# A two-layer attention and feed-forward network: first attention with query blocks made by DMA and banded relative products, feed-forward part that keeps its gate

## The edit

- The table entries beyond distance 64 are folded into the biases of K and V, for the upper and the lower half of the keys; only a band of at most 136 keys is left for the relative products, and the relative values use 64 by 64 products.
- The 8 queries of a group are neighbours. DMA writes the queries straight into zeroed tiles in block-diagonal form, with the three fp16 passes of the scores stacked on 96 rows, so that one matmul of 32 columns by head pairs does them. GpSimd makes no blocks; it takes over the scaling from ScalarE.
- Loads of a sequence are issued when the scores two sequences earlier are done, the first one during the projections. The heads are summed and multiplied by W_fc within the rounds; the merge stage is gone.
- The feed-forward part computes the gate once and ScalarE keeps it in SBUF; the product of gate and sigmoid goes to GpSimd, and the maxima of up are taken while the gate is processed.

```diff
-                def q_blocks(it, n):
-                    bb, c, buf = n // NC % 2, n % NC, n % 2
-                    if c == 0:
-                        pool.wait_ge(in_loaded[bb], 16 * in_dmas * (it + n // NB2 + 1))
-                    pool.wait_ge(s_ps, it * NB2 + n + 1)
-                    for i in (HI, LO):
-                        for hh in range(2):
-                            out_ = t["qd"][buf][i][:, hh * 256:(hh + 1) * 256].rearrange("p (g h i) -> p g h i", g=GC, h=8)
-                            src = t["q"][bb][:, hh, :, i].rearrange("p (i g) -> p g i", g=GN)[:, GC * c:GC * (c + 1), :]
-                            nc.gpsimd.tensor_tensor(
-                                out_, src.unsqueeze(2).broadcast_to((P, GC, 8, IN)),
-                                block[:, :].unsqueeze(1).unsqueeze(3).broadcast_to((P, GC, 8, IN)), ALU.mult)
-                        out_ = t["qd2"][buf][i][:, :].rearrange("p (g h i) -> p g h i", g=GC, h=H)
-                        src = t["q2"][bb][:, :, GC * c:GC * (c + 1), i].rearrange("p h g -> p g h")
-                        ins = nc.gpsimd.tensor_tensor(
-                            out_, src.unsqueeze(3).broadcast_to((P, GC, H, IN)),
-                            block[:, :].unsqueeze(1).unsqueeze(1).broadcast_to((P, GC, H, IN)), ALU.mult)
-                    ins.then_inc(qd_ready, 1)
...
+                done = in_loaded[bb]
+                for k, (pq, pk) in enumerate(SPLIT):
+                    for e in range(2):
+                        rows = slice((2 * k + e) * DH, (2 * k + e + 1) * DH)
+                        sp.dma_start(t["q"][bb][rows, e:NPAIR * 4:4, :], q_t[pq][:, b, e]).then_inc(done, 16)
+                    rows = slice(2 * k * DH, 2 * (k + 1) * DH)
+                    sp.dma_start(t["k"][bb][rows, :, :], k_t[pk][:, b]).then_inc(done, 16)
+                for part in (HI, LO):
+                    for i in range(IN):
+                        sp.dma_start(t["q2"][bb][part][i * DH:(i + 1) * DH, :, i, :], q2_t[part][:, b, :, i, :]
+                                     ).then_inc(done, 16)
+                sp.dma_start(t["v"][bb][:, :, :], v_t[:, b]).then_inc(done, 16)
...
+                        sp.wait_ge(s_ps, it * NB2 + NC * (bb + 1) + 2)
+                        sp.wait_ge(v_padded, it * 2 + bb + 1)
+                        load(sp, t, (it * 2 + bb + 2) % B, bb)
                         sp.wait_ge(x_out, it * NB2 + NC * (bb + 1) + 1)
-                        if relative:
-                            sp.dma_start(h_t[:, it * 2 + bb], t["h"][bb][:, :, :]).then_inc(h_stored[bb], 16)
-                            for r in range(IN):
-                                sp.dma_start(r_t[:, it * 2 + bb, :, IN - 1 - r, :],
-                                             t["r"][bb][r * DH:(r + 1) * DH, :, :]).then_inc(h_stored[bb], 16)
-
-
-                        load((it * 2 + bb + 2) % B, bb)
+                        for r in range(IN):
+                            sp.dma_start(r_by_i[:, it * 2 + bb, :, IN - 1 - r, :], t["r"][bb][r * DH:(r + 1) * DH, :, :]
+                                         ).then_inc(r_stored[bb], 16)
+                        sp.wait_ge(r_stored[bb], it * 16 * IN + 16 * IN)
+                        sp.dma_start(t["rt"][bb][:, :, :, :].rearrange("p t i g -> p t (i g)"), r_t[:, it * 2 + bb]
+                                     ).then_inc(r_loaded[bb], 16)
...
+                    for pp in range(2):
+                        for g in range(GC):
+                            for j in range(4):
+                                slot = 8 * j + 2 * pp
+                                by_row = t["q"][bb][:, slot:slot + 4, :].rearrange("p h (i g) -> p (h i) g", g=GN)
+                                nc.tensor.matmul(
+                                    psum[32 * j:32 * j + 32, buf * 2 + g // 2, (g % 2) * S:(g % 2 + 1) * S],
+                                    by_row[:, :, GC * c + g],
+                                    t["k"][bb][:, 2 * j + pp, :], start=(g % 2 == 0 and pp == 0), stop=False,
+                                    tile_position=(0, 32 * j), skip_group_check=True)
                     for g in range(GC):
-                        s_g = psum[:, buf * 2 + g // 2, (g % 2) * S:(g % 2 + 1) * S]
-                        if relative:
-                            off = GN - 1 - (GC * c + g)
-                            for k, (pq, pk) in enumerate(SPLIT):
-                                nc.tensor.matmul(s_g, t["qd2"][buf][pq][:, g * P:(g + 1) * P],
-                                                 tables["kw"][pk][:, off:off + S], start=(g % 2 == 0 and k == 0),
-                                                 stop=False, skip_group_check=True)
-                        else:
-                            ins = nc.tensor.matmul(s_g, t["q"][bb][:, c, g // 2, (g % 2) * P:(g % 2 + 1) * P],
-                                                   t["k"][bb][:, c, :], start=True, stop=True)
-                    if relative:
-                        for pq, pk in SPLIT:
-                            for g in range(GC):
-                                for hh in range(2):
-                                    ins = nc.tensor.matmul(
-                                        psum[hh * 64:(hh + 1) * 64, buf * 2 + g // 2, (g % 2) * S:(g % 2 + 1) * S],
-                                        t["qd"][buf][pq][:, hh * 256 + g * 64:hh * 256 + (g + 1) * 64],
-                                        t["k"][bb][pk][:, hh, :], start=False, stop=True, skip_group_check=True)
+                        q_0 = (GC * c + g) * IN
+                        first, last = max(q_0 - K, 0), min(q_0 + IN + K, S)
+                        for half, (k_0, k_1) in enumerate(((first if q_0 < S - K else P, P),
+                                                           (P, last if q_0 >= K else P))):
+                            if q_0 >= S - K and half == 1:
+                                k_1 = S
+                            if k_0 >= k_1:
+                                continue
+                            off = (GN - 1) * IN - q_0 + k_0
+                            for pq, pk in SPLIT:
+                                ins = nc.tensor.matmul(
+                                    psum[:, buf * 2 + g // 2, (g % 2) * S + k_0:(g % 2) * S + k_1],
+                                    t["q2"][bb][pq][:, :, :, GC * c + g].rearrange("p h i -> p (h i)"),
+                                    tables["kw"][half][pk][:, off:off + k_1 - k_0], start=False, stop=True,
+                                    skip_group_check=True)
                     ins.then_inc(s_ps, 1)
...
+                                                     start=(kt == 0 and k == 0), stop=(kt == 1 and k == 2),
+                                                     tile_position=(0, 32 * j), skip_group_check=True)
+                    for g in range(GC):
+                        q_0 = (GC * c + g) * IN
+                        halves = [kt for kt in range(2) if (kt == 0 and q_0 < S - K) or (kt == 1 and q_0 >= K)]
+                        for kt in halves:
+                            for k, (pv, pw) in enumerate(SPLIT):
+                                by_i = wt[pw][:, kt, g * P:(g + 1) * P].rearrange("p (h i) -> p h i", i=IN)
+                                for j in range(2):
+                                    col = (GN - 1 - (GC * c + g)) * P + 64 * j - (GN // 4 * P if kt == 0 else 0)
+                                    ins = nc.tensor.matmul(
+                                        psum[64 * j:64 * j + 64, 6, P + g * 64:P + (g + 1) * 64],
+                                        tables["vw"][pv][:, kt, col:col + 64], by_i[:, :, IN - 4 - 4 * j:IN - 4 * j],
+                                        start=(kt == halves[0] and k == 0), stop=(kt == halves[-1] and k == 2),
+                                        skip_group_check=True)
+                    ins.then_inc(v_done, 1)
...
+                def output(it, n):
+                    if n % NC != NC - 1:
+                        return
+                    pe.wait_ge(h_lo, it * 2 + n // NC + 2)
+                    pe.wait_ge(fc_added, it * 2 + n // NC + 1)
+                    for m in range(2):
+                        o = psum[:, 7, m * D:(m + 1) * D]
+                        for i in (HI, LO):
+                            nc.tensor.matmul(o, t["ones"][0:1, :], t["bias_parts"][i][0:1, :], start=(i == HI), stop=False)
+                        for kt in range(KT):
+                            for k, (ph, pw) in enumerate(SPLIT):
+                                ins = nc.tensor.matmul(o, t["hs"][ph][:, kt, m * P:(m + 1) * P], t["wo"][pw][:, kt, :],
+                                                       start=False, stop=(kt == KT - 1 and k == 2))
+                    ins.then_inc(fc_ps, 1)
+
+                rounds(pe, [(0, scores), (2, transposes), (3, values), (7, output)])
...
```

(67 more changed lines are left out.)

989 lines of the change are left out of this document (547 added, 442 removed).

## The computation

```python
# first attention: x + _L0_xattn_ref(layernorm(x), ctx, ctx, ...)
dist = jnp.clip(idx[None, :] - idx[:, None], -64, 64) + 64      # beyond 64 keys the table is constant
k_bias, v_bias = pos_k[dist], pos_v[dist]
attn_1 = jnp.einsum('bnqd,bnkd->bnqk', q, k)                   # q, k, v: projections with biases
attn_2 = jnp.einsum('bnqd,qkd->bnqk', q, k_bias)
w = softmax((attn_1 + attn_2) / sqrt(16))
heads = jnp.einsum('bnqk,bnkd->bnqd', w, v) + jnp.einsum('bnqk,qkd->bnqd', w, v_bias)
x = x + hidden(heads) @ W_fc + b_fc
# feed-forward part; act_qdq takes its scale from the maximum over the whole tensor
x_ = act_qdq(layernorm(x))
up, gate = act_qdq(x_ @ Wu.T), act_qdq(x_ @ Wg.T)
gate = act_qdq(gate * fixed_qdq_u16(sigmoid(gate)))
x = x + act_qdq(gate * up) @ Wd.T
```

## The kernel as it stood

| | us |
|---|---|
| time, median of 3 | 2840.11 (2838.23 to 2841.51) |
| profiled execution, its time and its span | 2839.11, 2837.4 |
| TensorE / VectorE / ScalarE / GpSimd busy | 2184.9 / 1751.5 / 1483.0 / 1420.0 |
| first attention's rounds, from the timeline | about 215 to 985 |
| merge with W_fc and loads for the next stage | about 985 to 1100 |
| feed-forward part | about 1100 to 1600 |

### One profiled run, no edit

How to read it: one execution, slowest core, us unless ns; L and a number is a source line. 1 busy time by engine, 2 the same in 40 slices (tenths; PEclk the granted TensorE clock), 3 DMA queues, 4 the chain that set the end, 5 groups by cost and what they waited for, 6 DMA issues and landing times.

```text
span 2837.4 us, 70509 instructions
## 1 busy us (share of the span) xinstructions
PE 2184.9 (77%) x25511; PEld 1673.8 (59%) x25511; DVE 1751.5 (62%) x4006; ACT 1483.0 (52%) x3860; POOL 1420.0 (50%) x1371
## 2 busy tenths in 40 slices
PE   0759999999999762698677585776767567899996
PEld 0438888888888631343236443554555466699985
DVE  5636767777777617647777656888778553233344
ACT  1437777777878511006764345888888332233331
POOL 2319889888989454000070003556556325733367
PEclk9889999999999965799798887999999668999998
DMA  5340121111112154000000253222222323333345
GB/s 149 118 141 22 28 46 26 31 42 31 41 28 44 43 159 144 0 0 0 0 0 0 71 153 73 43 30 38 37 30 38 89 87 90 101 87 91 90 103 150
DMA packets 331523, 177.06 MB, mean 62 GB/s; under 512 B 176364, under 2 KB 326662, under 8 KB 331014
## 3 DMA queue, kind: packets, MB, share of 16 engines
q1 hardware_dynamic: 325126, 156.71, 23.0%
q0 software_dynamic: 6144, 16.79, 2.0%
HBM read 88.07 MB, written 66.62 MB: 55 GB/s over the span
## 4 chain that ended last, share of the span: by engine, by line
POOL 34%; PE 32%; issue 19%; DVE 7%; ACT 3%; SPq 2%; DMA 2%; DVEq 1%; POOLq 1%; ACTq 0%
POOL q_blocks L643 10%; POOL q_blocks_rel L648 8%; POOL weights L655 7%; PE psum L1750 6%; PE psum L1160 4%; PE psum L249 3%; PE psum L1762 3%; PE psum L1216 2%; POOL xs_dr L1644 2%; POOL job_yg L1653 2%; POOL ff_a L1134 2%; POOL xh L1661 2%; PE psum L761 2%; PE psum L731 2%; PE psum L720 1%
## 5 line engine op out<-in xcount | busy, mean ns | idle before, releaser
L643 POOL TENSOR_TENSOR q_blocks<-q_b,block 128x256 f16<-128x256 f16 x512 | 385.3, 777 | 180.4 <-DMA q_by_i<-q_dr 106.7
L839 ACT ACTIVATE weights_t<-psum 128x512 f16<-128x512 f32 x512 | 279.2, 594 | 231.3 <-PE psum L731 230.7
L731 PE MATMUL psum<-ident,weights 128*128 128x128 f32 x2048 | 291.8, 288 | 136.9 <-POOL weights L655 130.6
L904 DVE SCALAR_TENSOR_TENSOR weights_t<-psum,weights_t 128x512 f16<-128x512 f32 x512 | 328.0, 681 | 41.1 <-ACT weights_t L839 40.5
L731 PEld LDWEIGHTS psum<-ident,weights 128*128 128x128 f32 x2048 | 230.8, 146 | 196.2 <-DVE weights_t L904 141.2
L655 POOL TENSOR_TENSOR weights<-weights,recip 128x1024 f32<-128x1024 f32 x128 | 242.2, 1892 | 198.4 <-DVE recip L899 198.4
L648 POOL TENSOR_TENSOR q_blocks_rel<-q_by_i,block 128x512 f16<-128x512 f16 x256 | 300.4, 1173 | 0.0
L823 ACT ACTIVATE weights<-masked_scores,negmax 128x256 f32<-128x256 f32 x512 | 253.1, 502 | 19.7 <-DVE negmax L894 19.6
L881 DVE TENSOR_REDUCE negmax<-psum 128x4 f32<-128x1024 f32 x128 | 156.8, 1225 | 158.1 <-PE psum L720 158.1
L823 ACT ACTIVATE weights<-psum,negmax 128x256 f32<-128x256 f32 x512 | 236.4, 489 | 10.8 <-DVE negmax L881 10.8
L710 PE MATMUL psum<-pos_k_skewed,q_blocks_rel 128*128 128x256 f16 x1536 | 191.8, 275 | 40.5 <-POOL q_blocks_rel L648 40.5
(11 more groups left out here) (275 smaller groups left out, 4307.7 us busy)
## 6 DMA issues: line engine op xcount, KB each, us to landing
xs_dr<-zeros SPq DMA_DIRECT2D x6, 1664.0 KB, 14.9
y_dr<-job_y SPq DMA_DIRECT2D x39, 256.0 KB, 2.5
cin<-in_ctx SPq DMA_DIRECT2D x18, 512.0 KB, 3.8
v_b<-v_dr SPq DMA_DIRECT2D x36, 256.0 KB, 3.1
v_dr<-vo SPq DMA_DIRECT2D x16, 512.0 KB, 2.9
k_dr<-k_part SPq DMA_DIRECT2D x64, 128.0 KB, 1.9
q_b<-q_dr SPq DMA_DIRECT2D x108, 64.0 KB, 3.5
k_b<-k_dr SPq DMA_DIRECT2D x108, 64.0 KB, 3.6
```

The costliest lines, as they stand in the source:

```text
L643: nc.gpsimd.tensor_tensor(out_, src.unsqueeze(2).broadcast_to((P, GC, 8, IN)), block[:, :].unsqueeze(1).unsqueeze(3).broadcast_to((P, GC, ...
L731: ins = nc.tensor.transpose(psum[:, 4 + kt, g * P:(g + 1) * P], t["w"][n % NW][:, g, kt * P:(kt + 1) * P], ident[:, :])
L839: nc.scalar.mul(t["wt"][n % 2][HI][:, kt, :], psum[:, 4 + kt, :], A_UP).then_inc(wt_hi, 1)
L904: nc.vector.scalar_tensor_tensor(t["wt"][n % 2][LO][:, kt, :], psum[:, 4 + kt, :], A_UP, t["wt"][n % 2][HI][:, kt, :], ALU.mult, ALU.subtr ...
```

## Expected

TensorE and GpSimd were taken to share the first attention's limit, with TensorE deciding after the change. Attention -130, merge net -55, feed-forward -65 and projections about +5 gave -245, about 2595; it predicted 2590 us, range 2490 to 2700.

## Measured

New time over old: 0.938, so faster.

The kernel takes 2665.81 us after the change (2660.84 to 2667.99) against 2840.81 before on the same chip: a ratio of 0.938, interval 0.9365 to 0.9398. The span of the profiled execution falls from 2837.4 to 2659.1 us, by 178.3.

A forecast was written before the change was run, and what follows sets the result against it.

The forecast's parts named there:

- TensorE and GpSimd share the limit: First attention's 128 rounds before the change: GpSimd's blocks 5.5 us, TensorE's products about 6.1, a round 6.0 on average.
- a round, with its output product and stalls, would take 4.9 to 5.1 us: First attention after the change: TensorE decides, 1.0 us less on each of 128 rounds, -130 us.
- the relative scores shrink with their columns: First attention, TensorE: 12 products of 256 columns (1.5 us) become about 18 of 88 on average.
- The merge stage, -75 us: Stage from 985 to 1060 us disappears, saving about 75 us; -55 after the feed-forward weights' cost.
- The 20 us: Loading and measuring the feed-forward weights, formerly hidden behind the merge stage, costs about 20 us again.
- The feed-forward products, -65 us: Feed-forward part: 24 of 96 products of 12 matmuls, 2.8 us each, are not made, saving 65 us.
- The pass for the maxima: Feed-forward part: TensorE sets the pace in this pass, on which the -65 us for products not made rests.
- the gate pass keeps VectorE's pace: Feed-forward part: gate pass stays at VectorE's pace, the product leaving VectorE being replaced by the maximum of up.
- The projections, +5 us: Projections pay about 5 us for halved bias writes and more stores.
- The loss named as the other side: First attention: 64-byte query runs or strided weight reads stretch rounds to 7.5 us, losing 190, about 2910; slower 0.04.

## Review

### Why the prediction held in direction and range and missed in its terms

It forecast a gain of about 250 us, 2590 in a range of 2490 to 2700; the kernel takes 2665.8 instead of 2840.8, a gain of 175. Direction and range held. The main cause of the gain is the first attention's round: it took 5.70 us with TensorE packed and GpSimd's query blocks at 5.3 to 5.4 just below, and takes 4.55 in the middle of a sequence with TensorE again packed. The total hides misses that partly cancel: against the forecast the projections lost 57 us more, the first attention gained 27 less, the feed-forward part 17 less behind its first product, and the merge with the set-up that it had hidden gained 10 more; 24 us came from the second attention, of which the forecast said nothing. That help was luck: without it the time would be about 2690 us, still in the range but near its end.

- **That TensorE and GpSimd share the limit** was right, and runs show it: with the blocks taken off GpSimd alone the kernel stayed at 2838.6 us and a round of 5.70; with TensorE alone lightened by about 2 us a round it stopped at 2778.7 us and a round of 5.31, with GpSimd never pausing. So the kernel before was set by TensorE, with GpSimd 0.4 us under it, and a round of 4.55 needs both.

- **That a round, with its output product and stalls, would take 4.9 to 5.1 us** (attention -130 us) was mis-sized: the mean from one maximum to the next went from 5.92 to 5.19 us, which is 92 of the stage's 102.8. Most of the rest is the stage's start: its first maximum comes 7.2 us after the barrier instead of 18.1, as the first loads now go out in the projections. The ordinary round came out better than forecast, 4.2 to 4.6 us. But each output product adds 2.4 us to one round in eight, and six times, every 16 rounds, a round takes about 13 us instead of 4.2. In TensorE's timeline of the kernel after:

```profile
373.14 0.95 PE L791 MATMUL psum<-weights_t,pos_v_by_key 128*64 128x64 f16 x48
378.63 1.08 PE L733 MATMUL psum<-k_pairs,q_blocks 96*32 96x256 f16 x15 [4.54 <-issue]
381.94 1.28 PE L733 MATMUL psum<-k_pairs,q_blocks 96*32 96x256 f16 x17 [2.23 <-issue]
383.15 1.50 PE L749 MATMUL psum<-pos_k_skewed,q_rel_blocks 128*128 128x128 f16 x12
384.45 1.91 PE L761 MATMUL psum<-ident,weights 128*128 128x128 f32 x8
```

TensorE waits 4.54 and 2.23 us for nothing that the profile shows but its instructions, in the first products behind the jump back of the loop. The products behind run slower, the transposes 1.91 us instead of 1.04. The granted clock fits that: it is 0.50, the lower level of 1.2 GHz, from the first wait's end on, and 0.96 again from 386.3 to 392 us (stretch, length, busy times, granted clock, DMA share and GB/s):

```profile
378.60:382.00 3.40, 1.14 (x19) 0.61 (x23) 0.00 (x0) 0.00 (x0) 0.00 (x0) 0.50 0.39 86
382.00:386.30 4.30, 4.30 (x41) 3.47 (x41) 1.36 (x2) 0.60 (x1) 0.00 (x0) 0.50 0.28 30
```

With the loop written out, and the loads at the same rounds, the time fell by 52 us to 2614.0. The kernel before had six such rounds too, of 9.5 to 12.1 us, and the prediction carried its stalls into an average without asking what they hang on. The Trainium skill, "Advanced Engine Details and Errata", section "ISA Cache", gives TensorE 128 KB of instructions and 256 of them in 16 KB. By these figures one pass of the loop, about 18432 / 8 = 2304 products with as many weight loads, is an estimated 290 KB, so the start of the loop is no longer there at the jump. The measured stall agrees with this; no run varied the length of the loop.

- **That the relative scores shrink with their columns** (from 12 products of 256 to about 18 of 88 on average) was right in the count and wrong in the price. Half of the rounds have 12 products of 128 columns and take 0.95 to 0.97 us. Cutting at key 128 gives the other half 24 products of 68 columns on average, and they take 1.72 us where 12 of 256 took 1.48; over all rounds that is 1.34 us, 0.14 less than before. With full width in all rounds, 24 of 128 columns, the kernel took 2689.2 us, only 23 more. Up to 128 columns a product costs the same here with its load of 128 columns of weights, 72 to 79 ns a pair; that the load sets this price is argued and was not tried alone. The gain on TensorE came from the scores (1.50 to 1.10 us) and from the relative values (1.51 to 0.57 or 0.95).

- **The merge stage, -75 us, less 20 for the weights of the feed-forward part that had hidden behind it,** came to -72.6 for its stretch and -64.7 in all: the first product of the feed-forward part starts 99.9 us behind its stage's start instead of 92.0. The 20 us were right all the same. GpSimd begins to quantise the weights 20 us into the stage instead of at once, VectorE's normalisation stands still beside it until it is through, and TensorE's first transposes come 52.6 us after the stage's start instead of 32.8. In VectorE's timeline before and after:

```profile
1088.93 18.12 DVE L1335 TENSOR_SCALAR fxn<-x_sb,mv,rstd 128x256 f32 x4 [0.48 <-DVE amax_sofar L1300]
...
981.74 31.68 DVE L1525 TENSOR_SCALAR fxn<-x_sb,mv,rstd 128x256 f32 x4 [0.48 <-DVE amax_sofar L1490]
```

What gave 12 us back is a wait that the change also took away: TensorE's first product used to wait until VectorE had quantised the whole input, and now starts as soon as the weights are there. TensorE before and after:

```profile
1166.31 9.84 PE L1160 MATMUL psum<-xq_t,wg_t 128*128 x36 [16.31 <-DVEq L1368]
...
1060.76 64.91 PE L1344 MATMUL psum<-xq_t,wg_t 128*128 x288 [4.53 <-DVE wd_t L1548]
```

- **The feed-forward products, -65 us.** The pass for the maxima fell by 61 us (132.1 to 70.9), close to what was forecast. The step that failed is that the gate pass keeps VectorE's pace: it grew from 110.6 to 127.2 us. VectorE's groups in that pass, after:

```profile
L1600 DVE TENSOR_REDUCE amax_new<-psum 128x1 f32<-128x1024 f32 x24 | 29.2, 1215 | 0.0
...
L1581 DVE TENSOR_SCALAR ff_b<-ff_a,scales 128x1024 f32<-128x1024 f32 x24 | 18.0, 752 | 22.4 <-POOL gated L1310 18.1 <-ACT ff_a L1433 2.9 <-DVE amax_sofar L1495 1.5
```

VectorE's four operations are as long as before (93.7 us in all, 92.9 before), but it waits 18 us for GpSimd's product before it may overwrite the buffer that GpSimd reads, where its own product had followed in its own order. This is read from the trace; the product was not put back alone. The last pass gave 4 us, and the gain of the stage from its barrier on is 40.5 us.

- **The projections, +5 us,** were the largest miss: +62. All the causes lie in code that the change touches. First, the queries are written with a stride of 32 elements between neighbours: 4.75 us instead of 1.52 on ScalarE and 4.64 instead of 1.38 on VectorE, both on the path of each step. With the writes in order and the same layout the projections ended 14.4 us earlier and the kernel took 2654.0 us. Second, GpSimd's set-up work grew from 41 to 59 us, by a pass over the value table that subtracts the end entries (13.4 us) and by the zeroing of the query tiles (14.0 us), while the other passes got 10 us shorter; beside it VectorE's scaling of x, 1.4 us alone, stood still for 22.1 and 23.7 us, where it had been 22.2 and 4.7 before the change. With 24 us of the table work left out the stage ended 25.8 us earlier and the kernel took 2639.4 us. The Trainium skill, "SBUF — State Buffer", section "Who interferes with whom", says that a VectorE instruction in a 2-port mode and GpSimd hold a shared pair of ports for whole instructions; the trace agrees, VectorE's instructions ending one by one with GpSimd's and 45.7 us of stalls becoming 21.8, though no run here shows the mode itself. Third, SyncE issues the first sequence's 26 loads, 12.6 us of issues, in front of the input of the last step, and TensorE's transposes wait 14.5 us for it:

```profile
229.03 7.82 SPq L625 DMA_DIRECT2D q_rel_blocks<-q_dr  x16
...
242.20 1.97 PE L282 MATMUL psum<-ident,cin 128*128 128x128 f32 x8 [14.48 <-DMA cin<-in_ctx]
```

This was read from the trace and not tried alone. The first attention, for its part, reaches its first maximum 11 us sooner after its barrier, so by these rows the early loads gained nothing in sum.

- **Not foreseen:** the second attention, with the same code, took 23.9 us less. Six of its rounds, at the jump back of its loop, took 6.0 to 6.4 us before, with VectorE idle for its instructions, and take 2.8 after. Its rounds' code is the same and only its place in the program moved, but the place alone does not explain it. In all three programs made from the kernel before these rounds took 6.0 to 6.4 us, and in all five made from the kernel after (each with itself counted) 2.8, even with the first attention's loop written out, which moves the code behind it further still. The cause stays open.

- **The loss named as the other side,** loads in 64-byte runs stretching the round, did not appear: the round is packed on TensorE, which waited for no load in the stretch from 300 to 900 us, and GpSimd waited 1.4 us for data.

### What to carry to other kernels

When two engines nearly fill a round, lightening the shorter one gives nothing and lightening the longer one gives only the gap between them, here 0.4 us of 5.7; take the load off both, and then price the round that is left. With products of 128 columns or fewer, count the pairs of weight load and product and not the columns. Charge a change of layout to the engine that writes it, follow the set-up work that it adds on another engine, and look at the rounds at a loop's jump by themselves before an average hides them.

### What the runs showed of the hardware

- An fp16 write of 128x1024 elements with 64 bytes between neighbours cost 4.75 us on ScalarE and 4.64 on VectorE, which also read one fp16 operand in that order. The same permutation with the stride on the fp32 source cost 1.27 and 2.11.
- 24 pairs of a load of 128 columns of weights and a product took 1.72 us at 40 to 96 columns and 1.73 at 128.
- A jump back of a loop of 2304 products on TensorE cost 8.6 to 9.2 us on top of a 4.2 us round, six times; written out, nothing. In the jump shown 1.8 of 8.6 us came from products behind the wait, at a granted clock of 0.50. In the second attention such a jump cost 3.3 us or nothing with the same code.
- VectorE's scaling of 128x256 fp32 values stood still beside GpSimd: four instructions took 22.1, 23.7 and, in the feed-forward part, 31.7 us for what takes 1.4. Mostly each ended when GpSimd changed to its next operation (in the feed-forward part every 8.0 us); one stood for 16.4 us over three operations, two of them zeroing memory.
